# An early projection, and the last transform, norms, feed-forwards and attention of a four-layer network as one block

## The diff under test

The projection from 192 to 96 channels moves from behind the last inverse to ahead of the second turn: the inverse column products now give transposed images of each half, the projection works on those, and 96 channels instead of 192 go through DRAM. The last inverse then has one half instead of two, and `filt` is gone. Everything after it, to the end of the kernel, stands in one block, without barriers; every engine issues its part in the order of chunk number plus a lag for each stage. The rows of the second turn are all loaded at once. The two norms that run at the same time have tiles of their own. Ahead of each small product of attention one filler product is issued, and 25 instead of 10 ahead of the wait in layer 1. On DVE and ACT the late stages are the same operations in `work` tables as before.

```diff
-SPREAD_WAIT, TURN_WAIT = 10, 14
+SPREAD_WAIT, TURN_WAIT = 25, 14
+PRODUCT_WAIT = 1
 
...
-        spec, colout, rowin = hid, rowf, colin
-        filt = [sb(f"filt{i}", [KP, 2, NB2 * W]) for i in range(R)]
+        spec = hid
+        images = [sb(f"images{i}", [C, max(KEPT), 2, 128]) for i in range(R)]
+        colout = [sb(f"colout{i}", [128, max(KEPT), C]) for i in range(R)]
         mirrored = [sb(f"mirrored{i}", [128, 2, HF]) for i in range(R)]
...
-                            last = nc.tensor.matmul(ps(key)[:, e * HF:(e + 1) * HF], k["ma"][:, f * 128:(f + 1) * 128],
-                                                    spec[n % R][:, i + e, :], start=True, stop=True)
+                            for half in range(2):
+                                at = (2 * e + half) * 128
+                                last = nc.tensor.matmul(ps(key)[0:C, at:at + 128],
+                                                        spec[n % R][:, i + e, half * C:(half + 1) * C],
+                                                        k["ma"][:, f * 128:(f + 1) * 128], start=True, stop=True)
...
                     take(pe, ("down", n))
-                    for half in range(2):
-                        last = nc.tensor.matmul(ps(("down", n))[0:C, 0:NB2 * W],
-                                                k["w2f"][:, half * C:(half + 1) * C],
-                                                filt[n % R][:, half, :], start=(half == 0), stop=(half == 1))
+                    for i in range(KEPT[n]):
+                        for half in range(2):
+                            last = nc.tensor.matmul(ps(("down", n))[:, i * C:(i + 1) * C], images[n % R][:, i, half, :],
+                                                    k["w2f"][0:C, half * C:(half + 1) * C], start=(half == 0),
+                                                    stop=(half == 1))
                     last.then_inc(filled(("down", n)), 1)
 
...
+                    if n:
+                        down(n - 1)
+                down(NC2 - 1)
             @block.scalar
...
+                def lowered(n):
+                    full(act, ("down", n))
+                    if n >= R:
+                        act.wait_ge(colout_stored[n % R], 16 * (n // R))
+                    nc.scalar.activation(colout[n % R][:, 0:KEPT[n], :].rearrange("p f c -> p (f c)"),
+                                         ps(("down", n))[:, 0:KEPT[n] * C], ACT.Copy).then_inc(emptied(("down", n)), 1)
+                    moved(act, ("down", n))
+                    act.dma_start(s.turn_dram[1][:, FIRST[n]:FIRST[n] + KEPT[n], :],
+                                  colout[n % R][:, 0:KEPT[n], :]).then_inc(colout_stored[n % R], 16)
+
+                for n in range(NC2):
+                    imaged(n)
+                    if n:
+                        lowered(n - 1)
+                lowered(NC2 - 1)
                 for i in range(R):
-                    act.wait_ge(colout_stored[i], 16 * ((NC2 - i + R - 1) // R + (1 if i == (NC2 - 1) % R else 0)))
+                    act.wait_ge(colout_stored[i], 16 * ((NC2 - i + R - 1) // R))
...
+LAG_2 = {"inv2": 0, "add": .25, "turn1": 1.9, "square1": 1.8, "sum1": 2.1, "std1": 2.25, "scale1": 2.3, "back1": 3.5,
+         "leave1": 3.75, "ff1": 4.45, "round1": 4.4, "bias1": 4.7, "cast_dve": 5.1, "cast_act": 5.95, "cast_pool": 0,
+         "ff2": 7.05, "round2": 7, "lift": 7.15, "join": 7.35, "turn2": 8.75, "square2": 8.7, "sum2": 9.05, "std2": 9.35,
+         "scale2": 9.6, "back2": 12.45, "leave2": 12.1}
+LAG_3 = {"attend": 0, "place": 0, "turn1": 2.35, "square1": 1.7, "sum1": 2.4, "std1": 2.25, "scale1": 2.75, "back1": 3.4,
+         "leave1": 3, "ff1": 4.1, "round1": 3.5, "bias1": 4.55, "cast_dve": 4.85, "cast_act": 5, "cast_pool": 0, "ff2": 6.6,
+         "round2": 6.45, "lift": 7.3, "join": 7.4}
+
+
+def by_lag(lags, first):
+
+    order = sorted((c + lag, i, stage, c) for i, (stage, lag) in enumerate(lags.items()) for c in range(NCH))
+    return [(stage, first + c) for _, _, stage, c in order]
+
+
+LATE_2, LATE_3 = by_lag(LAG_2, 0), by_lag(LAG_3, NCH)
+LATE_ORDER = LATE_2 + [("products", 0)] + LATE_3
...
+    banks = Banks(late_keys(LATE_2), alone=("gram",))
+    banks.add(["gram_k", "kv", "kvw", "all"] + late_keys(LATE_3))
...
+                def inv2(n):
+
+                    take(pe, ("inv2", n))
+                    for e in range(NB2 // 2):
+                        if n == 0 and e == 0:
+                            stay_warm(nc, s, ps(("inv2", n)), TURN_WAIT)
+                            pe.wait_ge(s.rows_first, 32)
+                        if e == (NB2 // 4 if n == 0 else 0):
+                            pe.wait_ge(s.rows_loaded[n], 32)
+                        last = nc.tensor.matmul(ps(("inv2", n))[0:C, 2 * e * W:2 * (e + 1) * W], s.rowin[n][:, e, :],
+                                                k["fi"][:, :], start=True, stop=True)
+                    last.then_inc(filled(("inv2", n)), 1)
+
...
+                def turn1(n):
+                    if n < NCH:
+                        moved(pe, ("inv2", n))
+                        turn("1", n, s.x_cols)
+                    else:
+                        moved(pe, ("attend", n))
+                        turn("1", n, s.x)
+
+                def turn2(n):
+                    pe.wait_ge(added, n + 1)
+                    turn("2", n, s.x_cols)
+
...
+                def product(key, after, rows, lhs, rhs):
+                    take(pe, key)
+                    stay_warm(nc, s, ps(key), PRODUCT_WAIT)
+                    moved(pe, after)
+                    nc.tensor.matmul(ps(key)[0:rows, 0:C], lhs, rhs, start=True, stop=True).then_inc(filled(key), 1)
+
+                def products(_):
+                    product("gram_k", "gram", C + 1, gram[:, :], k["wk3"][:, :])
+                    product("kv", "gram_k", C, k["wv3"][:, :], gram_k[:, :])
+                    product("kvw", "kv", C, kv[:, :], k["wff3"][:, :])
+                    product("all", "kvw", C + 1, k["wq3t"][:, :], kvw[:, :])
+                    for n in range(NCH):
+                        moved(pe, ("normal2", n))
+                    take(pe, ("attend", NCH))
+                    stay_warm(nc, s, ps(("attend", NCH)), PRODUCT_WAIT)
+                    moved(pe, "all")
+
+                work = {"inv2": inv2, "attend": attend, "turn1": turn1, "turn2": turn2, "back1": lambda n: back("1", n),
+                        "back2": back2, "ff1": ff1, "ff2": ff2, "products": products}
+                for stage, n in LATE_ORDER:
+                    if stage in work:
+                        work[stage](n)
 
             @block.scalar
             def _(act):
...
+                def add(n):
+                    full(dve, ("inv2", n))
+                    xcols = s.x[:, :].rearrange("c (y x) -> c x y", x=W)[:, n * NB2:(n + 1) * NB2, :]
+                    nc.vector.scalar_tensor_tensor(
+                        out=chunk(s.x_cols, n).rearrange("c (x y) -> c x y", y=W),
+                        in0=ps(("inv2", n))[0:C, 0:NB2 * W].rearrange("c (x y) -> c x y", y=W),
+                        scalar=k["shift2"][:, 0:1], in1=xcols, op0=ALU.add, op1=ALU.add).then_inc(
+                            emptied(("inv2", n)), 1)
+
...
-            ffn(nc, s, 2)
-            linear_attention(nc, s)
-        ffn(nc, s, 3, x_out)
+        late_layers(nc, s, x_out)
```

More of the change, by code:

```diff
@@ L1394, in filter_products @@
     for n in range(NC2):
[L1395 to L1402, removed]
+        keys += (spec[n + 1] if n + 1 < NC2 else []) + back[n] + ([("down", n - 1)] if n else [])
+    keys += [("down", NC2 - 1)]
     return keys
@@ L1601, in _, with imaged @@
                                 emptied(("dft1", n, i)), 1)
-                for n in range(NC2):
+                def imaged(n):
                     for i in range(0, KEPT[n], 2):
@@ L1614, in _ @@
[L1614 to L1618, removed]
+                            full(act, ("down", n - R))
+                        nc.scalar.activation(images[n % R][:, i:i + count, :, :].rearrange("p f h x -> p (f h x)"),
+                                             ps(key)[0:C, 0:count * 256], ACT.Copy).then_inc(emptied(key), 1)
@@ L1639, in _ @@
[L1639 to L1647, removed]
             @block.vector
@@ L1697, in _ @@
                         paired(n, 2, 2, keys[2], keys[3], 0, 1).then_inc(emptied(keys[2]), 1)
[L1699 to L1706, removed]
-                norm = norm_vector(nc, s, dve, link, ps, emptied)
@@ L1708, in _ @@
-                for stage, n in NORM_BEHIND:
-                    if stage != "last":
-                        norm[stage](n)
-                        continue
-                    if n + 1 < NC2:
-                        filtered(n + 1)
-                    full(dve, ("down", n))
-                    xcols = s.x[:, :].rearrange("c (y x) -> c x y", x=W)[:, n * NB2:(n + 1) * NB2, :]
-                    nc.vector.scalar_tensor_tensor(
```

(168 more changed lines are left out.)

305 lines of the change are left out of this document (109 added, 196 removed).

## The computation

```python
def spectral(x):                      # BN: batch norm with stored moments
    h = relu(BN1(einsum('bnc,hc->bnh', x, w1)))          # 96 -> 192
    X = fft(h, axis=1, norm='ortho')                     # over 3136 tokens
    xr = relu(X.real * rd - X.imag * idg + rb)
    xi = relu(X.imag * rd + X.real * idg + ib)
    y = ifft(xr + 1j * xi, axis=1, norm='ortho').real
    return BN2(einsum('bnh,ch->bnc', y, w2))             # 192 -> 96

def ffn(x):                           # q_mul: fp8e5 values, q_acc: fp16 values
    h = relu(q_acc(q_acc(q_mul(x) @ q_mul(W1).T) + q_mul(b1)))   # 96 -> 384
    return q_acc(q_acc(q_mul(h) @ q_mul(W2).T) + q_mul(b2))      # 384 -> 96

t = t + spectral(_ln_t(t))
t = t + ffn2(_ln_t(t))
t = t + linear_attention(_ln_t(t))    # no softmax: q (k^T v), 6 heads of 16
t = t + ffn3(_ln_t(t))
```

## The kernel as it stood

| | before |
|---|---|
| median of 3 runs | 568.03 us (567.88 to 569.83) |
| profiled execution | 570.13 us; span of the slowest core (5) 568.2 us |
| spans of the 8 cores | 556.5 to 568.2 us |
| mean granted clock of the cores | 0.860 to 0.886 |
| PE, DVE, ACT busy over the span | 488.0, 300.4, 160.4 us |

### Its profile

The page is one execution under the profiler, slowest core; times in us unless marked ns, Lnnn a source line. Parts: engine busy times, 40 slices in busy tenths (PEclk is TensorE's granted clock), DMA queues, the critical chain, the costliest instruction groups (busy, mean ns, idle before and its releaser), DMA issues. The chain is left out here.

```text
span 568.2 us, 7194 instructions; the slowest of 8 cores (556.5 to 568.2 us)
## 1 busy us (share of the span) xinstructions
PE 488.0 (86%) x2683; PEld 365.7 (64%) x2683; DVE 300.4 (53%) x607; ACT 160.4 (28%) x320; POOL 52.4 (9%) x43
## 2 busy tenths in 40 slices
PE   2899989999999665889999498999879996698973
PEld 1587878767978442349787277775778773394731
DVE  3799799736925423422323155540532465864666
ACT  4411212212111112234202032232112236751275
POOL 6200440000000000143000003000000001100011
PEclk9999989999999898786769655999999997786576
DMA  8700002630445450268602400335884410000002
GB/s 230 255 2 1 0 1 57 164 97 10 114 127 144 123 149 9 84 210 218 260 0 71 100 2 1 132 137 183 173 214 140 126 43 2 1 0 1 0 9 79
DMA packets 33366, 52.13 MB, mean 92 GB/s; under 512 B 2212, under 2 KB 28116, under 8 KB 32404
## 3 DMA queue, kind: packets, MB, share of 16 engines
q1 hardware_dynamic: 28340, 46.06, 28.4%
q10 hardware_dynamic: 4992, 5.60, 3.2%
HBM read 31.77 MB, written 19.89 MB: 91 GB/s over the span
## 5 line engine op out<-in xcount | busy, mean ns | idle before, releaser
L505 PE MATMUL psum<-stream_high,wconv_high 128*98 128x392 f32 (+1 forms) x248 | 81.2, 327 | 0.0
L505 PE MATMUL psum<-stream_low,wconv_high 128*98 128x392 f32 (+1 forms) x248 | 80.4, 324 | 0.0
L505 PE MATMUL psum<-stream_high,wconv_low 128*98 128x392 f32 (+1 forms) x248 | 80.1, 323 | 0.0
L153 PE MATMUL psum<-small_consts 128*128 128x320 f32 x122 | 39.1, 473 | 11.1 <-DMA small_consts<-small_in 11.1
L546 PE MATMUL psum<-band,vt 112*32 112x336 f32 (+6 forms) x312 | 40.2, 643 | 7.8 <-DMA band<-image 7.8
L505 PEld LDWEIGHTS psum<-stream_high,wconv_high 128*98 128x98 f32 x248 | 41.6, 168 | 6.0 <-issue 2.1
L505 PEld LDWEIGHTS psum<-stream_high,wconv_low 128*98 128x98 f32 x248 | 41.6, 168 | 4.0
L505 PEld LDWEIGHTS psum<-stream_low,wconv_high 128*98 128x98 f32 x248 | 41.6, 168 | 3.8
L546 PEld LDWEIGHTS psum<-band,vt 112*32 112x32 f32 x312 | 22.2, 132 | 25.2 <-issue 21.5
L153 PEld LDWEIGHTS psum<-small_consts 128*128 128x128 f32 x122 | 24.4, 206 | 21.7 <-DMA small_consts<-small_in 11.1
L1321 PEld LDWEIGHTS psum<-small_consts,x 96*112 96x112 f32 x112 | 23.8, 305 | 12.0 <-issue 10.2
(11 more groups left out here) (255 smaller groups left out, 863.3 us busy)
## 6 DMA issues: line engine op xcount, KB each, us to landing
band<-image SPq DMA_DIRECT2D x30, 224.0 KB, 4.3
image<-prob SPq DMA_DIRECT2D x12, 392.0 KB, 4.3
turn<-rowf SPq DMA_DIRECT2D x6, 768.0 KB, 3.3
colin<-turn SPq DMA_DIRECT2D x12, 336.0 KB
m<-m_in SPq DMA_DIRECT2D x1, 3584.0 KB, 20.2
colin<-turn ACTq DMA_DIRECT2D x12, 192.0 KB, 3.3
band<-image SPq DMA_DIRECT2D x12, 176.0 KB, 3.7
turn<-rowf ACTq DMA_DIRECT2D x5, 384.0 KB, 5.8
```

The lines of the kernel that those rows point to most:

```text
L153: nc.tensor.matmul(out[:, 0:WARM_COLS], s.k["ident"][:, :], s.small_consts[:, 0:WARM_COLS], start=True, stop=True)
L505: last = nc.tensor.matmul(ps(key)[0:2 * TAPS, 0:2 * pairs * QV], wconv[w][:, first:first + 2 * TAPS], rows if pairs == QC else rows[:, :, ...
```

## Forecast, written ahead of the run

The prediction gave three places a limit each: PE's clock and DVE in layer 1, PE in the column stage, PE and DVE in late layers. 8 - 10 + 13.5 + 8.5 = 20 us saved, less 2: 550 us, range 539 to 562.

## On the chip

Change in run time: -3.1%.

The kernel now takes 550.0 us (median of 4 runs, 548.69 to 552.42) against 567.95 us before. The ratio is 0.9687 with a 95% interval of 0.9654 to 0.972: 18 us faster, as forecast. Executions in which the cores of a die were granted a lower clock and took longer as a whole are left out of every ratio here; of the experiments that holds for one of the five executions of the kernel with the old products put back (582.84 us).

What follows compares the result with a forecast made beforehand.

Steps and rivals of the forecast that it cites:

- End of layer 1: End of layer 1: 25 fillers reach the transfer's landing, PE stays at full clock, stage some 21 us; 8 us saved.
- Column stage: Column transforms: 58 transposed inverse and 58 small projection products add 14 us of PE work, some 5 fit idle time; 10 us lost.
- Second turn: Rows through DRAM: last chunk's chain to the store gets longer, three barriers go; no separate term, within the column stage's 10 us.
- Rest of layer 2: Layer 2 after the turn: less PE work and interleaving bring 71.6 us to 58; 13.5 us saved.
- Layer 3: Layer 3: norm's gaps on DVE and feed-forward's gaps on PE fill each other, 55.5 to 47 us; 8.5 us saved.
- In-order queues: Whole kernel: in-order queues that now wait on each other take back 2 us of the saving.
- The strongest way to be slower: Interleaved block never fills engines, PE at clock 0.50, fillers overshoot, 14 us column work counts fully: 578 us; slower, chance 0.05.

## Afterwards

### Why the prediction came out right, though two of its steps did not

The prediction was 550 us: 8 us saved at the end of layer 1, 13.5 in the rest of layer 2 and 8.5 in layer 3, 10 lost in the column stage and 2 to queues that wait on each other. The kernel takes 550.0. What made it faster is the rest of layer 2 (29.6 us less in the profiles) and the end of layer 1 (10.9 us less), with 5.7 us from layer 3. Against them stand the longer column stage (11.2 us) and the second turn, the stretch in which the rows go through DRAM and come back (16.9 us).

**End of layer 1: right, a little small.** The prediction had 8 us from keeping PE busy until a transfer lands. The idle time of 8.15 us went, the stage behind it ran at clock 0.95 instead of 0.50 and took 18.4 instead of 29.3 us. With 10 fillers instead of 25 in the changed kernel the idle time was 8.76 us, the stage took 29.3 us again at clock 0.50, and the whole 562.4 us instead of 550.0. The Trainium skill, "TensorE: Matmul & The Clock Gate", in the section "Why this matters for your kernels", advises against idle gaps between bursts of products, since they put the clock back to half rate; the two traces agree, 0.50 with the gap and 0.95 without it. An idle gap was not needed everywhere: in layer 3 below the clock fell behind a stretch in which PE was never idle for more than 0.8 us.

**Column stage: right, as far as its PE work goes.** It was to pay 10 us for 58 transposed inverse products and 58 small projection products. Up to the end of the last product it grew by 11.2 us. By their own lines, whose ends overlap, the inverse products cost 13.8 instead of 10.6 us and the projection 13.8 us; PE's busy time grew by 15.3 us, where 14 were forecast, and its idle time, mostly waits for loaded columns, fell from 7.7 to 3.7 us. But the stage of 52.3 us that the prediction priced had the second turn in it, and as a whole that stage went to 80.3 us, 28.1 more.

**Second turn: wrong.** The prediction said only that the last chunk's chain to the store gets longer, and priced that within the 10 us. It put the loading of all rows at once at nothing, and it had three barriers going. Two went. The third closes the block of the transforms; it stood behind the last inverse and its norm, and since these moved to the late block, it stands between the issuing of the loads and the fillers. The turn went from 7.5 to 24.4 us. ScalarE issues sixteen loads in 10.40 us ahead of that barrier, PE idles 14.1 us, and then issues 14 fillers (10.4 us) that bridge nothing. With the loads issued by SyncE behind the barrier the kernel took 541.2 us and PE's idle time was 3.55 us; with the loads left and the fillers taken out, 541.4 us. So most of this is a cost of where the loads stand. With them moved the turn still took 12.9 us against 7.5 before.

**Rest of layer 2: right in kind, less than half the size.** 13.5 us were forecast, from 71.6 to 58; with the small products counted it went from 74.9 to 45.2 us, 29.6 less. The failed step is "Interleaved, filling and draining included, I expect 58": the estimate of 58 for busy times of 42 (PE) and 41 (DVE) was far too wary. PE was busy 40.2 us of 45.2 at clock 1.00, DVE 37.7. The cause has two parts, each shown by putting it back alone in the changed kernel. With PE's old work of this stage (half of the last inverse, products of the projection's shape) put back, the stage took 58.8 us, 13.6 more, and the kernel 564.5. With the stages in series in the same block it took 57.0 us, 11.7 more, and the kernel 561.9. If the two add, which no run shows, they are 25.3 of 29.6 us; the remainder, which was not isolated, has the barriers and the copies of hidden channels in it. The early projection thus costs 11.2 us where PE has to do it among the columns and returns about 13.6 where PE would else be the limit: nearly even by this working. The order of the stages returns 11.7 us for no added work. Some 8 of them remain on cores that keep nearly full clock in series (52.8 to 53.4 us at 0.94 to 0.97); the rest is the clock that the interleaved stage keeps.

**Layer 3: smaller than forecast on the slowest core, at a low clock.** 8.5 us were expected from filling gaps, 5.7 came. The prediction expected a mixed clock there and did not price it. From 505.4 to 528.5 us PE was busy in every microsecond and at clock 0.50:

```profile
505.39:528.50 23.11, 23.11 (x84) 15.61 (x83) 14.34 (x33) 12.34 (x29) 2.25 (x3) 0.50 0.00 0
```

The cores of one execution differ here, though they run the same instructions. In the changed kernel five cores had 0.69 in layer 3 and took 45.9 to 46.5 us, two had 0.79 and took 43.1 and 43.3, and core 7 kept its clock up. Its line stands first, and below it is a core of the kernel with the stages in series at nearly the same clock:

```profile
500.25:539.80 39.55, 29.68 (x141) 14.83 (x139) 29.45 (x70) 23.65 (x56) 4.94 (x7) 0.93 0.10 31
510.01:555.90 45.89, 31.51 (x141) 15.46 (x139) 31.66 (x70) 24.12 (x56) 4.26 (x7) 0.91 0.09 27
```

So at about equal clocks the order is worth 6.3 us of layer 3 as well, and the low clock on the slowest core costs 7.0 us (46.54 against 39.55), which hides that gain in the time of the kernel. In series, cores with 0.82 to 0.91 all took 45.9 to 46.1 us, and the one with 0.60 took 51.5. Why one core is granted more than another here stays open.

**In-order queues: the 2 us were not isolated.** In the interleaved stage PE's idle times are all under 0.8 us; together they are 5.0 us, and no run shows what part of them the fixed order causes.

The strongest way to be slower was a late block that never fills PE at clock 0.50. Layer 3 had that clock for 23 us, but with PE full; layer 2 had 1.00. The 578 us named for that case are not added up: 568 us with 14 us of PE work added and nothing saved would be 582, and 574 with the 8 us of layer 1 kept.

So the agreement to the microsecond is luck: 16.9 us of turn that were missed stand against 16.1 us of layer 2 that were missed. With the second error alone the forecast would have been some 16 us too high, and the kernel near 534 us by that estimate, below the range of 539 to 562 that was given.

### What to carry to other kernels

Look at every barrier that a change leaves in place or moves, and at what each engine's queue must issue ahead of it: sixteen DMA issues at 0.65 us are 10 us for all engines, however soon the data lands. A filler is only worth its time when the transfer is under way while it runs, so it belongs ahead of the barrier or beside the loads, and it has to be counted again when either moves. When several stages on different engines are woven into one order, start from the busiest engine's busy time, and do not expect one margin for all. The longer weave here, layer 2, took 45.2 us for 40.2 of PE; the shorter one, layer 3 on the core that kept 0.93 of its clock, took 39.6 for 29.7. Leave the busiest engine less work first: in layer 2 every microsecond of PE put back cost about 0.9. And read a stage on all cores before judging it: one core of the same execution may have the clock that the slowest one lacks.

### What the runs showed of the hardware

- An issue of a load of 64 partitions in pieces of 384 bytes (twelve loads of 4 pieces a partition, four of 2) took 0.65 us of ScalarE's queue on average (16 in 10.40 us) and 0.71 us of SyncE's (16 in 11.30 us); a store of 128 partitions in one contiguous piece each took 0.33 us.
- The products of attention read their moving operand with 224 bytes between neighbouring elements, and took 1004 ns an entry where products of the same shape (97 x 96, 448 columns) with contiguous data took 538, both at full clock (an fp32 product makes two entries). The first line is of the kernel with the stages in series, whose granted clock was 1.00 over the first three products (513.08 to 518.01 us), the second of the changed kernel:

```profile
L1780 PE MATMUL psum<-xn,allw x14: 987/1004/1007, 513.1 to 528.1; 97*96 97x448 f32 x14
```

```profile
L1098 PE MATMUL psum<-val,small_consts x14: 537/538/542, 317.7 to 328.0; 97*96 97x448 f32 x14
```

- The same products take 1006 ns an entry in the changed kernel, at a clock of 0.50 for most of them: at this stride half the clock cost them nothing. The Trainium skill, "SBUF — State Buffer", in its note on cachelines in the section on the DMA port swizzle, says that each access that crosses to another 16-byte line pays a penalty. The two lines above agree with it for one stride; others were not tried.
- On the slowest core of the changed kernel the clock fell to 0.50 at the start of layer 3, with and without fillers around the small products, with no idle time of PE over 0.8 us in the 45 us ahead of it. Core 7 of the same execution ran the same instructions and was granted 0.93 over layer 3. In the kernel with the stages in series the slowest core had 0.98 through the norms of layer 3 (518.01 to 536.60 us), and another core 0.60 over the whole layer. Why is open; no run here separates it.
